# Attention two heads deep, with probabilities transposed by key block in two rounded parts and normalised on GpSimd

## The diff under test

Value products of a head now come two slots after its scores, and its transposes one slot after, grouped by key block: block 0 (512 query columns), block 1 (384), and blocks 2 and 3 together (384). Probabilities and `vw` of key blocks 0 and 1 are kept as a rounded part and a remainder (`pTh`, `pTl`, `vwh`, `vwl`) and multiplied as three `float32r` products; blocks 2 and 3 stay f32. The probabilities are normalised on GpSimd, which also rounds the queries (ScalarE did). The eight value products are spread over slots 0 to 5, all in one bank. Further: 76 small bf16 products are issued ahead of the first transposes, the small loads at the start are in another order and waited for apart, the value weights are made earlier, and some buffers are laid over others in another way.

```diff
             def attend(b, h, part):
-                q3 = (QT - 1) * 128
-                for kt in range(QT - 1):
-                    pe.matmul(o_bank[:, kt * 128:q3], vw[:, kt, h * D:(h + 1) * D],
-                              pT[:, h % 2, kt, kt * 128:q3], start=(h == 0 and kt == 0),
-                              stop=False)
-                pe.wait_ge(act_pT, 32 * b + 4 * h + 4)
-                for kt in range(QT):
-                    last = pe.matmul(o_bank[:, q3:], vw[:, kt, h * D:(h + 1) * D],
-                                     pT[:, h % 2, kt, q3:], start=False,
-                                     stop=(h == H - 1 and kt == QT - 1))
...
+                    for kt in range(2):
+                        o, w = o_bank[:, kt * 128:T], slice(h * D, (h + 1) * D)
+                        p = slice(at, at + T - kt * 128)
+                        pe.matmul(o, vwh[:, kt, w], pTh[:, h % 2, p], start=(h == 0 and kt == 0), stop=False)
+                        pe.matmul(o, vwl[:, kt, w], pTh[:, h % 2, p], start=False, stop=False)
+                        pe.matmul(o, vwh[:, kt, w], pTl[:, h % 2, p], start=False, stop=False)
+                        at += T - kt * 128
+                else:
+                    pe.wait_ge(act_pT, 24 * b + 3 * h + 3)
+                    pe.matmul(o_bank[:, 256:T], vw23[:, 0, h * D:(h + 1) * D], pT23[:, h % 2, 0:256],
+                              start=False, stop=False)
+                    pe.matmul(o_bank[:, 384:T], vw23[:, 1, h * D:(h + 1) * D], pT23[:, h % 2, 256:384],
+                              start=False, stop=(h == H - 1)).then_inc(pe_av, 1)
...
# TensorE, one slot
+                    for qt in range(QT):
+                        scores(b, s, qt, odd)
+                    if s in (0, 1, 3, 4, 5):
+                        values(b, {0: 0, 1: 2, 3: 4, 4: 6, 5: 7}[s], first)
...
+                    if has_one:
+                        transposes(*one, 0)
+                        transposes(*one, 1)
+                    if has_two:
+                        attend(*two, 0)
...
+                    if has_one:
+                        transposes(*one, 2)
+                    if has_two:
+                        attend(*two, 1)
+                    if s in (0, 1, 3):
+                        values(b, {0: 1, 1: 3, 3: 5}[s], first)
...
# GpSimd
+            def query_parts(b, h):
+                pool.wait_ge(dve_q, 8 * b + h + 1)
...
+                pool.tensor_copy(qT[0][:, h % 2, :], qT_in[:, h % 2, :]).then_inc(pool_qh, 1)
+                pool.wait_ge(pool_qh, 8 * b + h + 1)
                 pool.tensor_tensor(qT[1][:, h % 2, :], qT_in[:, h % 2, :], qT[0][:, h % 2, :].bitcast(F32),
                                    ALU.subtract).then_inc(pool_ql, 1)
+            def normalise(b, h):
+                for qt in range(QT):
...
+                    p = pr[:, h % 2, PR[qt]:PR[qt + 1]]
+                    pool.tensor_scalar(p, p, rinv[:, h % 2, qt:qt + 1], None, ALU.mult).then_inc(pool_pn, 1)
...
+                for s in range(H):
+                    if s < H - 1:
+                        query_parts(b, s + 1)
...
+                    if not early and s < 3:
+                        dispatch(b - 2, 3 * s, min(3 * s + 3, SCATTERS))
+                    if early and b == 0 and s > 0:
+                        split_expert(s - 1)
...
+                    normalise(b, s)
...
# VectorE
-                def scale(qt):
-                    p = pr[:, h % 2, PR[qt]:PR[qt + 1]]
-                    dve.tensor_scalar(p, p, rinv[:, h % 2, qt:qt + 1], None, ALU.mult).then_inc(dve_pn, 1)
...
+            def weights_rest(b, h, j):
+                dve.wait_ge(act_pT, 24 * b + 3 * h + j + 1)
+                at, n = ((0, 512), (512, 384))[j]
+                dve.tensor_tensor(pTl[:, h % 2, at:at + n], t_bank[(3 * h + j) % 2][:, 0:n],
+                                  pTh[:, h % 2, at:at + n].bitcast(F32), ALU.subtract).then_inc(dve_pTl, 1)
...
# start, TensorE
+            pe.wait_ge(dve_one, 1)
+            for _ in range(76):
+                pe.matmul(o_bank[:, 0:128], one_bf[:, :], one_bf[:, :], start=True, stop=True)
```

More of the change, by code:

```diff
@@ L228, in block_kernel @@
         xsT = [sb(f"xsT{i}", [128, 2, D], F32R) for i in range(2)]
[L230 to L234, removed]
+        wq_in, wkv_in = carve(pr[:, 1, :], [(1, H * D), (1, 2 * D)])
+        wo_in = vw23[:, 1, :]
+        wvT, wo_sum = carve(p23_flat, [(1, D), (1, H * D // 2)])
+        y_in = [vw23[:, 0, :], vw23[:, 1, :]] + carve(pr_flat, [(1, 2 * T), (1, 2 * T)])
+        y_in += [w[:, :, :].rearrange("p a n -> p (a n)") for w in (kT_in, qT_in)]
+        y_in += carve(wd_sb[:, :, :, :].rearrange("p e c n -> p (e c n)"), [(1, 2 * T), (1, 2 * T)])
         bank = [ctx.enter_context(nc.psum_tensor(f"bank{i}", [128, 512], F32)) for i in range(8)]
@@ L241, in block_kernel @@
         a_bank, b_bank = bank[6], bank[7]
-        wvo_bank = [t_bank[0], b_bank]
+        wvo_bank = t_bank
         def k_bank(b):
-            return bank[2] if isinstance(b, int) and b == 0 else a_bank
+            return bank[2] if isinstance(b, int) and b == 0 else b_bank
         def r_bank(b):
@@ L315, in _ @@
             for e in range(E):
+                if e == 2:
+                    sp.wait_ge(pad_ready, 1)
+                    sp.dma_start(xs_dram[E * CAP:XS_ROWS, :].rearrange("(m p) r -> p m r", p=128),
+                                 sparerows).then_inc(pad_out, 16)
                 if e > 1:
@@ L417, in body @@
             def body(b, last):
[L419 to L430, removed]
+                early = isinstance(b, int) and b < 2
+                for s in range(H):
+                    if s < H - 1:
+                        query_parts(b, s + 1)
+                    elif not last:
+                        query_parts(b + 1, 0)
+                    if not early and s < 3:
+                        dispatch(b - 2, 3 * s, min(3 * s + 3, SCATTERS))
+                    if early and b == 0 and s > 0:
+                        split_expert(s - 1)
+                    if early and b == 1 and s < 2:
+                        split_expert(H - 1 + s)
+                    if s == 2 and not last:
+                        rstds(b + 1, 0)
+                    if s == 3 and not (early and b == 0):
+                        rstds(b - 1, 1)
+                    if s == 3 and not early:
+                        release(b - 2)
+                    normalise(b, s)
             pool.sem_inc(rows_free, 1)
@@ L452, in _ @@
             pool.wait_ge(wd_zero, 1)
[L454 to L470, removed]
+            body(0, False)
+            body(1, False)
             with pool.Fori(2, B - 1) as b:
@@ L532, in project_k @@
                 if not isinstance(b, int) or b > 0:
-                    pe.wait_ge(dve_q, 8 * b)
+                    pe.wait_ge(dve_xl, b + 1)
                 pairs(k_bank(b)[:, :], cols(wk_sb, 0, D), cols(xnT, 0, T), (dve_xl, b + 1)).then_inc(pe_k, 1)
[L536 to L550, removed]
@@ L552, in queries, with values @@
-            def queries(b, h):
[L554 to L559, removed]
+            def values(b, n, first):
+                i, kt = VW_ORDER[n]
+                if n == 0:
+                    if first:
+                        pe.wait_ge(dve_xl, 1)
+                        pe.wait_ge(dve_wlo, 3)
+                    else:
+                        pe.wait_ge(dve_kT, b + 1)
+                        pe.wait_ge(dve_placed, b)
+                elif n == 4:
+                    if first:
+                        pe.wait_ge(dve_vw, 3)
+                        pe.wait_ge(dve_wlo, 4)
+                    else:
+                        pe.wait_ge(dve_x2, b)
+                elif n == 7:
+                    if first:
+                        pe.wait_ge(dve_vw, 5)
+                    else:
+                        pe.wait_ge(act_xn2T, b)
+                else:
+                    pe.wait_ge(*{1: (dve_vw, 6 * b + 1), 2: (act_vw, 6 * b + 2), 3: (dve_vw, 6 * b + 2),
+                                 5: (dve_vw, 6 * b + 4), 6: (act_vw, 6 * b + 5)}[n])
+                pairs(b_bank[:, :], cols(xnT, kt * 128, (kt + 1) * 128),
+                      cols(wvo_sb, i * 512, (i + 1) * 512)).then_inc(pe_vw, 1)
@@ L560, in queries @@
+            def queries(b, h):
+                if not (isinstance(b, int) and b == 0 and h == 0):
                     pe.wait_ge(dve_q, 8 * b + h)
@@ L567, in scores @@
                 if qt == 0:
+                    if not (isinstance(b, int) and b == 0 and h == 0):
+                        pe.wait_ge(dve_negs, 32 * b + 4 * h)
                     pe.wait_ge(dve_q, 8 * b + h + 1)
@@ L578, in scores, with transposes @@
                 ins.then_inc(pe_s, 1)
[L580 to L584, removed]
-                else:
[L586 to L589, removed]
+            def transposes(b, h, j):
+                first = isinstance(b, int) and b == 0 and h == 0
+                if j == 0:
```

(201 more changed lines are left out.)

186 lines of the change are left out of this document (87 added, 99 removed).

## What the kernel has to compute

```python
q = (x @ Wq + bq).reshape(Bsz, Tlen, NUM_HEADS, HEAD_DIM)
kv = x @ Wkv + bkv
k, v = (kv[..., :HEAD_DIM], kv[..., HEAD_DIM:])
q = q + pe[None, None, :, :]          # after a transpose to (b, h, t, d)
k = k + pe[None, :, :]
scores = jnp.einsum('bhqd,bkd->bhqk', q, k) * scale
scores = jnp.where(causal[None, None, :, :], scores, jnp.finfo(scores.dtype).min)
probs = jax.nn.softmax(scores, axis=-1)
attn = jnp.einsum('bhqk,bkd->bhqd', probs, v)
out = jnp.transpose(attn, (0, 2, 1, 3)).reshape(Bsz, Tlen, NUM_HEADS * HEAD_DIM) @ Wo
...
x = x + attention(layernorm(x))
h = layernorm(x)
topk_w, topk_idx = top_k(softmax(h @ Wr), 2)   # weights normalised to sum 1
x = x + sum over the two experts of w * (silu(h @ Wg[e]) * (h @ Wu[e])) @ Wd[e]
```

## Baseline

| | |
|---|---|
| median of 3 runs | 668.3 us (668.25 to 673.63) |
| profiled execution | 673.26 us, span 671.3 us |
| mean granted TensorE clock | 0.971 |
| PE busy | 616.4 us (92%) |
| VectorE busy | 512.0 us (76%) |
| ScalarE busy | 392.3 us (58%) |
| GpSimd busy | 261.8 us (39%) |
| attention stage | about 15 to 484 us of the span |
| expert stage | about 484 to 645 us |

### Its profile

One profiled execution on the slowest core, in us unless ns is written; L12 is line 12 of the kernel. 1 busy time (PEld: TensorE's weight loads), 2 busy tenths in 40 slices (PEclk: granted clock), 3 DMA queues, 4 the chain that ended last, 5 costly groups with the idle time before them and its releaser, 6 DMA issues.

```text
span 671.3 us, 14135 instructions
## 1 busy us (share of the span) xinstructions
PE 616.4 (92%) x4031; PEld 545.4 (81%) x4032; DVE 512.0 (76%) x1703; ACT 392.3 (58%) x1127; POOL 261.8 (39%) x246
## 2 busy tenths in 40 slices
PE   4999999999989999996999999999997999999950
PEld 2788788888868988885888888888797999999950
DVE  5888798888868897884889798899688456555636
ACT  3677566756747775673676676676743344444420
POOL 3864332362153226114321621532445644444430
PEclk9999999999989999997999999999999899999985
DMA  9226000000010000000000000001013212222219
GB/s 269 62 65 172 2 2 1 14 22 0 2 34 0 0 8 24 0 3 24 13 1 1 32 1 1 25 9 33 29 43 91 80 55 63 63 64 57 65 59 349
DMA packets 34867, 30.91 MB, mean 46 GB/s; under 512 B 4880, under 2 KB 31216, under 8 KB 34800
## 3 DMA queue, kind: packets, MB, share of 16 engines
q1 hardware_dynamic: 30160, 20.51, 11.0%
q0 software_dynamic: 4352, 8.99, 3.9%
q10 hardware_dynamic: 288, 0.66, 0.3%
HBM read 17.93 MB, written 12.21 MB: 45 GB/s over the span
## 4 chain that ended last, share of the span: by engine, by line
PE 57%; issue 17%; DVE 11%; POOL 7%; DMA 3%; ACT 3%; SPq 1%; POOLq 0%; DVEq 0%; ACTq 0%
PE bank L507 10%; PE bank L511 9%; PE bank L508 9%; PE bank L771 6%; PE bank L589 6%; PE bank L605 5%; PE bank L610 4%; POOL qT L406 4%; PE bank L760 3%; DVE pr L1068 3%; POOL xs_dram L395 2%; PE bank L745 1%; ACT pr L856 1%; PE bank L570 1%; DVE qT_in L1043 1%
## 5 line engine op out<-in xcount | busy, mean ns | idle before, releaser
L406 POOL TENSOR_TENSOR qT<-qT_in,qT 128x512 fp32r<-128x512 f32 x64 | 85.0, 1328 | 218.3 <-ACT qT L851 216.7
L856 ACT ACTIVATE pr<-pr,nmax 128x128 f32<-128x128 f32 (+3 forms) x256 | 142.4, 559 | 38.1 <-DVE nmax L1055 36.0
L864 ACT COPY pT<-bank 128x128 f32<-128x128 f32 (+3 forms) x256 | 105.6, 423 | 83.1 <-PE bank L589 81.0
L1055 DVE CUSTOM_DVE_ANT_0 pr<-bank,cst 128x128 f32<-128x128 f32 (+3 forms) x256 | 117.3, 489 | 46.9 <-PE bank L511 41.7
L589 PE MATMUL bank<-cst,pr 128*128 128x128 f32 x640 | 104.0, 275 | 6.0 <-issue 5.5
L1068 DVE TENSOR_SCALAR pr<-pr,rinv 128x128 f32<-128x128 f32 (+3 forms) x256 | 102.1, 443 | 2.3
L482 POOL DMA_INDIRECT y_dram<-pr,wgu_in x72 | 69.2, 960 | 79.9 <-ACT pr L952 76.8
L589 PEld LDWEIGHTS bank<-cst,pr 128*128 128x128 f32 x640 | 79.2, 141 | 19.3 <-issue 9.2
L605 PE MATMUL bank<-pT,vw 128*128 128x384 f32 (+2 forms) x384 | 94.8, 383 | 0.0
L605 PEld LDWEIGHTS bank<-pT,vw 128*128 128x128 f32 x384 | 71.0, 190 | 24.1
L507 PE MATMUL bank<-kT,qT 128*128 128x256 f32 (+2 forms) x192 | 81.1, 422 | 1.1 <-POOL qT L406 0.7
(11 more groups left out here) (154 smaller groups left out, 1229.9 us busy)
## 6 DMA issues: line engine op xcount, KB each, us to landing
wgu_in<-xs_dram SPq DMA_DIRECT2D x72, 65.0 KB, 1.8
x_all<-L_attn_x SPq DMA_DIRECT2D x8, 256.0 KB, 5.3
pT<-y_dram SPq DMA_DIRECT2D x4, 512.0 KB, 4.9
vw<-y_dram SPq DMA_DIRECT2D x4, 512.0 KB, 7.8
out<-x_all SPq DMA_DIRECT2D x8, 256.0 KB, 6.6
wgu_in<-L_ffn_Wg SPq DMA_DIRECT2D x9, 176.0 KB, 2.3
wgu_in<-L_ffn_Wu SPq DMA_DIRECT2D x9, 176.0 KB, 2.4
wd_sb<-L_ffn_Wd SPq DMA_DIRECT2D x2, 576.0 KB, 6.3
```

The costliest lines, as they stand in the source:

```text
L406: pool.tensor_tensor(qT[1][:, h % 2, :], qT_in[:, h % 2, :], qT[0][:, h % 2, :].bitcast(F32), ALU.subtract).then_inc(pool_ql, 1)
L856: act.activation(p, p, ACT.Exp, bias=nmax[:, h % 2, qt:qt + 1], scale=-1.0, accum_out=rsum[:, h % 2, qt:qt + 1]).then_inc(act_p, 1)
L864: act.copy(pT[:, h % 2, 0:qt + 1, qt * 128:(qt + 1) * 128], t_bank[qt % 2][:, 0:(qt + 1) * 128].rearrange("p (k q) -> p k q", q=128)).then ...
L1055: dve.tensor_tensor_reduce(out=pr[:, h % 2, PR[qt]:PR[qt + 1]], in0=s_bank[qt], in1=cst[:, C_MASK + T - w:C_MASK + T], scale=-SCALE, scala ...
```

## Timing with the edit

Run time went up by 12.6%.

The changed kernel took 755.0 us (754.41 to 755.62, 4 runs), the kernel before 670.8 us beside it. The ratio is 1.126, with a 95% interval of 1.121 to 1.132: slower by an eighth, outside the forecast range.

The account below looks back on a forecast made before the run. The prediction took TensorE to bound the attention stage. From 668.3 us it took off 25 for the value products and 2 for the start and added 7 for waits: 648 us, range 634 to 662.

Parts of the forecast that it names:

- the price of the normalising: GpSimd, per head in attention: normalising 1,280 columns at about 1.7 us, 3.6 us with subtraction and cast, fitting on average.
- the way to the other side: GpSimd's multiply at the subtraction's rate, 3.3 us a head: GpSimd becomes the limit, about 680 us; slower by over 1%: 0.09.
- all waits: Bunched dispatches, batch 0 and a VectorE with hardly any slack together give back about 7 us.
- The waits in the first batch: Batch 0, where 2.5 us of expert splitting joins each head on GpSimd: part of the 7 us given back.
- The gain: Value products on TensorE, 2.3 us a head before: the new form saves about 0.4 us a head, 25 us over 64 heads.
- about even: VectorE gives up normalising, takes remainders of 896 probabilities and two more value copies: over 90% busy in a shorter batch.
- its 2 us: Start of the kernel: dummy products and earlier value weights may give 2 us.

## Looking back

### Why the prediction was wrong

**Main cause: GpSimd's multiply takes 4.39 us a head, and GpSimd became the limit.** The prediction priced normalising 1,280 columns on GpSimd at 1.7 us a head. The trace after shows four multiplies of 649, 927, 1,254 and 1,559 ns. With the cast (0.61) and the subtraction (1.29) a head has 6.29 us. A batch has eight heads, 8 dispatches of 0.99 us and two small powers of 1.04: 50.3 + 7.9 + 2.1 = 60.3 us before any gap, where a batch had taken 58.4 (409.1 / 7) before. It then took 66.3 (464.0 / 7): the other 6 us are gaps, for the most part waits of GpSimd for VectorE (32.4 us for queries and 15.5 for reciprocals in the whole run). With only 16 columns multiplied, the same four instructions took 1.37 us a head and the kernel 677.4 us instead of 755.0. So 78 of the 84 us lost hang on the length of that multiply. With all the multiplying moved to ScalarE it took 693.4 us, 62 less.

**The step that failed** is the price of the normalising, 1.7 us a head, taken from the rate of a cast (0.79 us for 704 columns; in proportion 1,280 columns come to 1.44 us, so the 1.7 already has something on top). A copy of the probabilities does cost about that: in a run where the four forms were tried side by side it took 611 ns for 512 columns, and 1.80 us for a head's four tiles. There a multiply by a scalar cost 1,558 ns for 512 columns, with a constant 1,487. In the change the multiply grows by (1559 - 649) / 384 = 2.4 ns a column between 128 and 512 columns, and the copy by 0.84. No row of the trace before showed a multiply by a scalar on GpSimd, and the arithmetic that was there, the subtraction at 1.33 us for 512 columns, was the nearer kin. The prediction named it as the way to the other side, GpSimd as the limit with 3.3 us of multiplying a head and about 680 us, and gave 0.09 to being slower by over 1%. The mechanism was that one; even it was priced too low, by 1.1 us a head and 75 us.

The Trainium skill, page "GPSIMD Engine Reference", section 2.1, explains a floor of about 2.5 cycles an element for two-input work by one shared read port, and prices no scalar multiply. That reason does not lead one to expect a one-input multiply slower than a two-input one; here it is: 1,558 ns against 1,057 for 512 columns. The measurement decides.

**Waiting cost TensorE twice.** It waited 65.0 us for the multiply, where 7 us had been put down for all waits. Then it ran slower: both the change and the kernel with the short multiply have 3,851 matmul records, but they are busy for 632.6 against 603.9 us, at a mean granted clock of 0.941 against 0.973. One place where it can be seen (by microsecond: length, PE busy with its instructions, granted clock, then the two DMA columns; and the seven transposes that ended two waits):

```profile
39.00:40.00 1.00, 0.97 (x5) 1.00 0.92 275
40.00:41.00 1.00, 0.00 (x0) 1.00 0.19 69
...
42.00:43.00 1.00, 0.00 (x0) 0.64 0.00 0
43.00:44.00 1.00, 0.78 (x4) 0.50 0.00 0
44.00:45.00 1.00, 1.00 (x6) 0.50 0.00 0
...
49.00:50.00 1.00, 1.00 (x6) 0.94 0.69 180
```

```profile
33.52 0.99 PE L623 MATMUL bank<-cst,pr 128*128 128x128 f32 x7 [2.84 <-POOL pr L431]
...
43.22 1.76 PE L623 MATMUL bank<-cst,pr 128*128 128x128 f32 x7 [3.25 <-POOL pr L431]
```

After 3.25 us without a matmul the granted clock was 0.50, that is 1.2 GHz instead of 2.4, and it came back at about 49 us, with TensorE busy without a pause from 43.22 on. Seven transposes took 1.76 us instead of 0.99. The Trainium skill has this in "TensorE: Matmul & The Clock Gate", part 1: the clock is throttled by default, and activity releases it. This trace agrees, with the fall to 0.50 in the pause and the 0.94 of the last line.

**The waits in the first batch were foreseen, their size was not.** There 2.5 us of expert splitting join each head. The timeline of GpSimd shows it working through without a pause, 56.22 to 64.89, for one head:

```profile
56.22 4.27 POOL L431 TENSOR_SCALAR pr<-pr,rinv 128x128 f32<-128x128 f32 x4
60.44 0.61 POOL L419 CAST qT<-qT_in 128x512 fp32r<-128x512 f32 x1
61.14 1.29 POOL L421 TENSOR_TENSOR qT<-qT_in,qT 128x512 fp32r<-128x512 f32 x1
62.37 0.77 POOL L436 CAST wgu_sb<-wgu_in 128x704 fp32r<-128x704 f32 x1
63.22 1.69 POOL L438 TENSOR_TENSOR wgu_sb<-wgu_in,wgu_sb 128x704 fp32r<-128x704 f32 x1
64.89 4.26 POOL L431 TENSOR_SCALAR pr<-pr,rinv 128x128 f32<-128x128 f32 x4
```

8.67 us a head, against 5.80 for a slot before: the first output came at 101.0 us instead of 74.4, and at 80.7 with only 16 columns multiplied.

**The gain was over-priced: 25 us forecast, 7.5 measured.** The value products were put at 2.3 us a head before, counted from the start of their first weight load (209.86). That load runs under the score product ahead of it. In the kernel before:

```profile
210.09 1.46 PE L605 MATMUL bank<-pT,vw 128*128 128x384 f32 x6
...
212.21 0.47 PE L507 MATMUL bank<-xnT,wq_sb 128*128 128x512 f32 x1
```

Their first matmul started only at 210.09, and the next head's first matmul at 212.21: 2.12 us. Against 1.88 us after, that saves 0.24 us a head, 15 us in all. With multiply and remainder both short, the kernel took 666.0 us with rounded products and 673.5 with f32 ones. TensorE's busy time differs by 15.9 us between the two and its idle time by 8.0 the other way, so only half of the saving shows in the time.

**VectorE "about even" was right as a sum and wrong as a price.** Its busy time hardly changed (507.9 us after, 512.0 before). But its remainder of the probabilities now stands between two transposes of the same head, since there are only two banks for them, and behind four masks and a value copy. With the short multiply TensorE waited 23.1 us for it, and shortening the remainder to 16 columns gave 11 us (677.4 to 666.0). Waits of 14.3 us stayed. At the longest the subtraction started directly behind VectorE's masks and value remainder, and ScalarE's copy would have let it start only 0.16 us earlier; 6.3 of the 14.3 us follow two pauses of VectorE whose cause is open. No run changed VectorE's order, so what another order would give is not shown.

**The start did not gain its 2 us.** The dummy products and the earlier value weights were put at 2 us. The first rounded score product did start earlier, at 14.84 us instead of 16.16. But even with the multiply short the first output came at 80.7 us instead of 74.4, and with the remainder short too at 79.3. A batch's last value product now comes one slot later, and a slot had taken 5.80 us; that this is the cause was not tried apart.

So with both suspects shortened the time was 666.0 us, the forecast's 648 plus the 18 us by which the gain was over-priced. That the two numbers fit is luck: the waits and the later first output, which the forecast did not have at this size, are in the 666.0 as well. Nor would a kernel that computes everything reach it, since both short forms leave work out; with all of the work done, the best of these runs is the one with the multiply on ScalarE, 693.4 us, slower than the kernel before.

### What to carry to other kernels

Price an operation that changes its engine by a row of the same kind of operation on the new engine; a cast or copy does not price a multiply. If no such row exists, price the bad case first, add up the new engine's work for a whole batch, and give that case a real chance when the sum comes near the batch's length. Count a gain on TensorE from matmul start to matmul start, and look at what must release each buffer once work in order is moved between engines.

### What the runs showed of the hardware that was not expected

- On GpSimd, f32, 128 partitions, 512 columns, in place: copy 611 ns, multiply by a broadcast tensor 1,057, by a constant 1,487, by a per-partition scalar 1,558. At 16 columns the last still takes 342.
- GpSimd's multiplies did not hang on VectorE: four of them took 4.28 us where VectorE was busy for 2.69 of 5.50 us, and 4.27 where it was busy for 4.25 of 5.00.
- The same multiplies by a per-partition scalar, 128 to 512 columns, took 408 ns on average on VectorE, 555 on ScalarE and 1,097 on GpSimd, each in a kernel of its own.
- No engine has to be full for a kernel to be late: with the multiply on VectorE, that engine was busy for 52.73 and TensorE for 51.76 us of 60 in mid attention, and the kernel took 721.2 us, 44 more than with the short multiply on GpSimd.
